# GpSimd's additions between its weight splits, another order on TensorE, and VectorE rounding expert 0's half chunks

## What was changed

On GpSimd, the split of expert 2 moves ahead of the second layer norm's `invert` calls and is done like those of experts 0 and 1 in pieces of 128 columns (`EARLY` = 3); GpSimd rounds it itself. The additions of experts 1, 2 and 3 move between the splits: after the split of expert 5, 6 and 7 each one expert is added. SP's loads are shifted by one expert to match. For expert 0's half chunks VectorE rounds (`tensor_copy`) and subtracts, and ScalarE's rounding goes; TensorE waits for VectorE's count there. On TensorE the 7 and 5 fillers become 13 in front, the context's spectra move ahead of the `open_projection` calls, `values(1)` moves up behind `correlations(0)`, and the two `add_residual` calls move up, each ahead of a `weight_spectra`. ScalarE's list follows suit.

```diff
-FILL_FIRST, FILL_SECOND = 7, 5
+FILL = 13
...
-        LEAD_BY_SCALAR = 2
+        LEAD_BY_SCALAR, EARLY = 2, 3
...
-        SPLITS = [2 * (H // PIECE if e < LEAD_BY_SCALAR else 1) for e in range(E)]
+        SPLITS = [2 * (H // PIECE if e < EARLY else 1) for e in range(E)]
...
-            for e in range(RING + LEAD_BY_SCALAR):
+            for e in range(RING + EARLY):
                 load_expert(e)
...
-                if e >= 1 and e + RING + LEAD_BY_SCALAR - 1 < E:
-                    load_expert(e + RING + LEAD_BY_SCALAR - 1)
+                if e >= 1 and e + RING + EARLY - 1 < E:
+                    load_expert(e + RING + EARLY - 1)
...
+            def lead(e, k):
+
+                gp.tensor_copy(weh[:, e, k, :], we_sb[:, e % RING, k, :]).then_inc(lead_p, 1)
+                gp.wait_ge(lead_p, 2 * (e - LEAD_BY_SCALAR) + k + 1)
+
+            for e in range(LEAD_BY_SCALAR, EARLY):
+                gp.wait_ge(in_we[e], 16)
+                for k in range(2):
+                    lead(e, k)
+                    rest(e, k)
             invert(1, 0)
             invert(1, 1)
             gp.wait_ge(route_ok, 1)
-            for e in range(LEAD_BY_SCALAR, E):
...
-            for e in range(1, E - 1):
+            def add_expert(e):
                 for half in range(2):
                     gp.wait_ge(scaled_ok, 2 * e + half + 1)
                     gp.tensor_tensor(acc[:, half, :], acc[:, half, :], scaled[:, half, :], ALU.add).then_inc(acc_ok, 1)
...
+            for e in range(EARLY, E):
+                gp.wait_ge(in_we[e], 16)
+                for k in range(2):
+                    lead(e, k)
+                    gp.tensor_tensor(wel[:, e, k, :], we_sb[:, e % RING, k, :], weh[:, e, k, :].bitcast(F32),
+                                     ALU.subtract).then_inc(we_split, 1)
+                if e >= 5:
+                    add_expert(e - 4)
+            for e in range(E - 4, E - 1):
+                add_expert(e)
...
             def chunk(n, halves):
                 gelu(n, halves)
-                lead_of_hidden(n, halves)
+                if n >= HC:
+                    lead_of_hidden(n, halves)
...
+            normalise(x_sb, 0, 1)
             x_spectra(0)
-            normalise(x_sb, 0, 1)
...
             exponentials(0)
+            take(v_proj, 0, vf, 0, v_ok, 1)
             weights_turned(0)
             lead(1, 0)
+            exponentials(1)
             lead(1, 1)
-            exponentials(1)
-            take(v_proj, 0, vf, 0, v_ok, 1)
...
             def rest_of_hidden(n, halves):
                 last = halves.stop - 1
-                ve.wait_ge(hid_hi, unit(n, last))
+                if n < HC:
+                    ve.wait_ge(gelu_ok, unit(n, last))
+                    if n >= SLOTS:
+                        ve.wait_ge(y_expert, unit(n - SLOTS, last))
+                    ve.tensor_copy(hidh[:, n % SLOTS, halves, :], hid[:, n % 2, halves, :]).then_inc(hid_hi_v, 1)
+                    ve.wait_ge(hid_hi_v, unit(n, last))
+                else:
+                    ve.wait_ge(hid_hi, unit(n, last) - 2 * HC)
...
             pe.wait_ge(warm_ok, 1)
-            keep_busy(FILL_FIRST, 3)
+            keep_busy(FILL, 3)
+            context_spectra(0)
+            context_spectra(1)
             pe.wait_ge(dc_ok, 1)
             pe.wait_ge(in_rows, 16)
             for half in range(2):
                 open_projection(0, 6, half)
                 open_projection(1, 4, half)
-            keep_busy(FILL_SECOND, 3)
-            context_spectra(0)
-            context_spectra(1)
             x_spectra(0)
...
             correlations(0)
+            values(1)
             head_sums(1)
             weights_turned(0)
             correlations(1)
+            add_residual(0)
             weight_spectra(0)
-            values(1)
             repeated(0)
             weights_turned(1)
-            add_residual(0)
+            add_residual(1)
             weight_spectra(1)
             output_products(0)
             repeated(1)
             attention(0)
-            add_residual(1)
```

More of the change, by code:

```diff
@@ L197, in build @@
         h_mm, gelu_ok, hid_hi, hid_ok = sem("hidden_products"), sem("gelu_done"), sem("hidden_lead"), sem("hidden_split")
+        hid_hi_v = sem("hidden_lead_by_vector")
         x2t_mm, x2t_ok, x2_in = sem("x2_turned"), sem("x2_turned_in_sbuf"), sem("x2_in_the_sum")
@@ L449, in _ @@
             normalise(x2, 1, 1)
-            lead_of_hidden(1, HALF[0])
             gelu(2, HALF[0])
             lead_of_tokens(1)
-            lead_of_hidden(2, HALF[0])
             chunk(3, HALF[0])
@@ L861, in project @@
                 for k, (w, t) in enumerate(operands):
-                    pe.wait_ge(hid_ok if k == 2 else hid_hi, unit(n, last))
+                    if k == 2:
+                        pe.wait_ge(hid_ok, unit(n, last))
+                    elif n < HC:
+                        pe.wait_ge(hid_hi_v, unit(n, last))
+                    else:
+                        pe.wait_ge(hid_hi, unit(n, last) - 2 * HC)
                     for half in range(halves.start, halves.stop):
```

## The program it belongs to

```python
# part 1: x + tanh(g0) * autocorrelation(layernorm(x), ctx, ctx)
K, V = K[:, :, :Lq, :], V[:, :, :Lq, :]
corr = irfft(rfft(Q) * conj(rfft(K)), n=56)       # per head, over positions
w, idx = top_k(corr.mean(-1), 4); w = softmax(w)  # 4 shifts for each head
out = sum_k w[k] * roll(V, -idx[k]) ; out = out @ Wo + bo
# part 2: x + tanh(g1) * experts(layernorm(x))
logits = xf @ Wr + br                             # 8 experts, 2 chosen per token
weights = softmax(where(logits >= second largest, logits, -inf))
h = gelu(einsum('td,edh->eth', xf, W1) + b1)      # 128 -> 512 in each expert
expert_out = einsum('eth,ehd->etd', h, W2) + b2   # 512 -> 128
out = einsum('etd,te->td', expert_out, weights)
```

## Where the time went without the edit

| what | us |
|---|---|
| median of 3 runs | 135.31 (135.04 to 135.76) |
| profiled execution, device time | 134.32 |
| its span in the trace | 132.5 |
| PE busy, PEld busy | 116.3, 95.6 |
| DVE, ACT, POOL busy | 82.8, 82.9, 65.7 |

### One profiled run, no edit

The page is one execution under the profiler, slowest core; times in us unless marked ns, Lnnn a source line. Parts: engine busy times, 40 slices in busy tenths (PEclk is TensorE's granted clock), DMA queues, the critical chain, the costliest instruction groups (busy, mean ns, idle before and its releaser), DMA issues.

```text
span 132.5 us, 1688 instructions
## 1 busy us (share of the span) xinstructions
PE 116.3 (88%) x560; PEld 95.6 (72%) x560; DVE 82.8 (62%) x163; ACT 82.9 (63%) x117; POOL 65.7 (50%) x68
## 2 busy tenths in 40 slices
PE   6399997999789999999999990199999999999960
PEld 2079545544579898999999980189999999999950
DVE  1650285666668788658798400789765765765992
ACT  3023867442659996978878850156877877877910
POOL 3169047900330007999999999897330330330710
PEclk9977998569999999999999999658999999999998
DMA  3995001440000000495736000021040040000003
GB/s 83 288 366 228 0 0 16 147 161 0 0 0 0 2 5 0 101 315 185 265 116 196 3 0 0 2 95 43 0 138 0 7 137 1 0 0 0 0 2 139
DMA packets 3865, 10.08 MB, mean 76 GB/s; under 512 B 728, under 2 KB 1096, under 8 KB 3856
## 3 DMA queue, kind: packets, MB, share of 16 engines
q1 hardware_dynamic: 3152, 9.43, 21.2%
q10 hardware_dynamic: 672, 0.55, 1.4%
q0 software_dynamic: 32, 0.00, 0.0%
HBM read 9.49 MB, written 0.49 MB: 75 GB/s over the span
## 4 chain that ended last, share of the span: by engine, by line
PE 48%; POOL 26%; ACT 9%; DVE 7%; DMA 4%; issue 3%; DVEq 0%; POOLq 0%
PE bank L864 17%; PE bank L839 15%; POOL wel L320 14%; POOL weh L318 9%; DMA rows_sb<-in_bias_rows 4%; PE bank L710 3%; ACT prod L402 3%; PE bank L731 2%; ACT hidh L410 2%; PE bank L773 2%; PE bank L787 2%; POOL cf L326 1%; PE bank L706 1%; PE bank L780 1%; PE bank L702 1%
## 5 line engine op out<-in xcount | busy, mean ns | idle before, releaser
L583 DVE TENSOR_TENSOR hidl<-prod,hidh 128x896 fp32r<-128x896 f32 (+1 forms) x37 | 46.3, 1257 | 18.2 <-ACT hidh L410 18.2
L402 ACT ACTIVATE prod<-bank,col_sb 128x896 f32<-128x896 f32 (+1 forms) x37 | 33.5, 906 | 21.0 <-PE bank L839 13.7
L410 ACT CAST hidh<-prod 128x896 fp32r<-128x896 f32 (+1 forms) x37 | 31.1, 841 | 1.1
L326 POOL TENSOR_TENSOR cf<-cf,kf 128x448 f32<-128x448 f32 x12 | 16.9, 1415 | 24.6 <-DVE kf L627 24.5
L864 PE MATMUL bank<-hidl,weh 128*128 128x448 f32 x64 | 19.8, 378 | 6.0 <-DVE hidl L583 6.0
L839 PE MATMUL bank<-xth,weh 128*128 128x448 f32 x64 | 19.8, 378 | 0.0
L864 PE MATMUL bank<-hidh,weh 128*128 128x448 f32 x64 | 19.5, 374 | 0.0
L839 PE MATMUL bank<-xtl,weh 128*128 128x448 f32 x64 | 19.5, 373 | 0.0
L839 PE MATMUL bank<-xth,wel 128*128 128x448 f32 x64 | 19.5, 373 | 0.0
L864 PE MATMUL bank<-hidh,wel 128*128 128x448 f32 x64 | 19.4, 373 | 0.0
L320 POOL TENSOR_TENSOR wel<-we_sb,weh 128x512 fp32r<-128x512 f32 x12 | 18.4, 1532 | 1.0
(11 more groups left out here) (111 smaller groups left out, 118.6 us busy)
## 6 DMA issues: line engine op xcount, KB each, us to landing
we_sb<-in_w_experts SPq DMA_DIRECT2D x8, 512.0 KB, 4.4
route_b<-route_scratch SPq DMA_DIRECT2D x8, 448.0 KB, 3.9
out<-vf SPq DMA_DIRECT2D x2, 224.0 KB, 1.9
tb<-in_tab_b SPq DMA_DIRECT2D x1, 297.0 KB, 6.9
ta_c<-in_tab_ctx SPq DMA_DIRECT2D x1, 274.8 KB, 4.9
wa_sb<-in_w_attn SPq DMA_DIRECT2D x1, 256.0 KB, 5.5
x_sb<-in_x ACTq DMA_DIRECT2D x1, 224.0 KB, 4.0
x_sb<-in_x SPq DMA_DIRECT2D x1, 224.0 KB, 3.7
```

What stands on the lines that cost most here:

```text
L326: gp.tensor_tensor(acc[:, half, :], acc[:, half, :], scaled[:, half, :], ALU.add).then_inc(acc_ok, 1)
L402: act.activation(hid[:, n % 2, halves, :], bank[:, 2 * (n % 2):2 * (n % 2) + 2, 0:TOK][:, halves, :], ACT.Gelu, bias=col_sb[:, P_B1 + n:P_ ...
L410: act.copy(hidh[:, n % SLOTS, halves, :], hid[:, n % 2, halves, :]).then_inc(hid_hi, 1)
L583: ve.tensor_tensor(hidl[:, n % SLOTS, halves, :], hid[:, n % 2, halves, :], hidh[:, n % SLOTS, halves, :].bitcast(F32), ALU.subtract).then ...
```

## Timing with the edit

New time over old: 0.915, so faster.

The changed kernel's median is 123.37 us (122.86 to 131.06, four executions) against 135.18 us (133.57 to 135.76, four) beside it: a ratio of 0.915 [0.9042, 0.9259]. The forecast was 125.2 with a range of 123.2 to 128.2. Single executions of all these kernels are some microseconds longer at a lower mean granted clock (here 131.06 us at 0.921, against 123.46 at 0.986); ratios leave those out.

The account below looks back on a forecast made before the run. TensorE bounds the kernel from 38.8 us, apart from a hole from 79.7; part 1 is a chain through all engines. Terms -8.4 - 2.5 - 0.5 + 0 + 1.3 = -10.1 take 135.31 to 125.2 us, range 123.2 to 128.2.

Parts of the forecast that it names:

- Additions between splits: GpSimd's additions placed between its splits close TensorE's hole and the low clock after it: -8.4 us.
- done before VectorE wants to take expert 2: Condition for the -8.4: GpSimd's addition of expert 1 ends at 65.6, against VectorE's take at 73.4, 7.8 us early.
- rival D: GpSimd's splits slow beside VectorE, from 3.9 us per half split, so the hole stays: 136.9 us, chance 0.03.
- Start of TensorE: Fillers and context's spectra in front let TensorE's x spectra start at 9.7 in place of 12.18: -2.5 us.
- Order of the dense products: TensorE in part 1: moving `values(1)` and the two `add_residual` calls saves 0.5 us.
- I lean to the full clock: Dense order in part 1: -0.8 at full clock, +1.0 if it falls; full clock favoured but not wholly, so -0.5.
- Rival A: Part 1 (up to 38.8 us) keeps its slow clock, short matmuls still standing between dense ones: 127.2 us, chance 0.20.
- 1.0 in place of 3.0: Under a slow part 1 clock, the start gives 1.0 us of gain in place of 3.0.
- Expert 2's split ahead of `invert`: On GpSimd, the early split just fits before `invert` is due at 31.3: 0 us, at most +1.3.
- VectorE's rounding: Expert 0's half chunks: VectorE's copies, 0.48 us each, delay the routes and make TensorE wait at `turn_routes`: +1.3 us.
- Rival B: VectorE's copy is short, 0.34 to 0.39 us, TensorE waits 0.3 to 0.7: 124.2 to 124.6 us, chance 0.15.
- The sign that the prediction names: For VectorE's rounding: TensorE idle about 1 us before `turn_routes`; no idle there would mean too much was charged.

Follow-up runs that it names:

- experiment 1: Kernel before with only the additions of experts 1, 2 and 3 moved behind the splits of experts 5, 6 and 7: 126.92 us, 0.9416.
- experiment 5: Changed kernel with `values(1)` and the two residual products back in their old places: 123.13 us, 0.9146; on a third chip 124.11 us, 0.9189.
- experiment 9: Changed kernel with old dense order, ScalarE's rounding of expert 0 and expert 2 split after the routes; additions stay between splits: 123.08 us, 0.9094.
- experiment 7: Changed kernel with the dense products in their old places and ScalarE rounding expert 0's half chunks again: 122.59 us, 0.9101.
- experiment 3: Changed kernel with ScalarE rounding expert 0's half chunks again, run on two chips: 124.05 us, 0.9133, and 123.84 us, 0.916.
- experiment 6: Changed kernel with ScalarE's rounding again, plus 3 fillers ahead of the first repeated product and 5 ahead of the second half's output products: 124.84 us, 0.924.
- experiments 2 and 4: The first: changed kernel, all additions behind the last split again, 130.61 us. The second: kernel before with only part 1's new order, 133.36 us.

## Looking back

### Why the prediction was right, and where it failed

**Additions between splits, -8.4: right.** Behind `turn_routes` the changed kernel won 9.0 us, and the additions alone 8.1 (experiment 1). The step "done before VectorE wants to take expert 2" held with 5 us in hand, not the forecast's 7.8, because six half splits took 65.72 - 48.73 = 17.0 us (2.83 each where 2.63 was taken) and the addition 2.01 where the earlier trace rows has 1.12. The mean of 2.63 was over all twelve, the last of which ran while VectorE stood; the first six took 16.8 us in the kernel before too, the seventh starting here:

```profile
67.25 1.48 POOL L318 CAST weh<-we_sb 128x512 fp32r<-128x512 f32 x1
```

The addition of the earlier trace rows also ran while VectorE stood; now VectorE subtracts beside it. The Trainium skill's "GPSIMD Engine Reference", section "Key points", says that GpSimd contends for SBUF with VectorE instructions that have two SBUF inputs. The trace agrees in kind (2.01 against 1.12 us), far from rival D's 3.9 us for a half split. That the clock needs no separate repair was right too: with the stop gone it stays at 1.00. The other 0.6 us of the 9.0 is the pace described in the last section, which no term of the sum has and which differed between two profiles of experiment 5's kernel: luck, as far as the runs show.

**Start of TensorE, -2.5: right.** The x spectra began at 9.42 (9.7 was taken, -2.8 in place of -2.5). The reason held: no wait for the bias rows, clock 1.00 from 8.5 to 12 us. Every profile with this order has them at 9.2 to 9.8; the old order has them at 12.18, and at 13.98 in experiment 1.

**Order of the dense products, -0.5: this step failed.** From the x spectra to the first hidden product is 26.84 us after and 38.80 - 12.18 = 26.62 before, +0.2. Undone, it takes 35.47 - 9.55 = 25.92: the order costs some 0.9 us in these executions, 1.3 by the ratios of experiment 5, 0.9 to 1.7 at equal clock by its table. Two things went wrong in the working. "I lean to the full clock, since the stretch before 22 us gains two dense products" was wrong: the clock fell to 0.50 after 20 us all the same, in all profiles of the new order but one. And the sum was wrong even at full clock, where it has -0.8: the one profile whose clock did not fall takes 26.42, only 0.2 less than before. The sum counted the moved products as equal pieces of one queue. The residual product of the first half went ahead of weight spectra 0, on which the next chain hangs, and put it 1.4 us later or more (21.29 and 22.41 against 19.92), while `values(1)` left a place where TensorE, as the 0.87 us ahead of 22.59 shows, now waits. Rival A had the clock alone for a cause; its 2.0 us is more than the ratios show. Nor does its 1.0 in place of 3.0 follow from the two terms, which with the order at the low clock give -2.5 + 1.0 = -1.5, and with both at their slow ends -0.8 + 1.0 = +0.2.

**Expert 2's split ahead of `invert`, 0: right.** 1.24 us of idle time ahead of `invert` remain. What the split brings is within the noise (experiment 9).

**VectorE's rounding, +1.3: right in kind, too large.** Expert 0's stage grew by 0.64 against before and by 0.52 against the same kernel without it. The mis-sized term is the copy: 0.387 us, not 0.48, and seven copies of 0.09 less are the missing 0.65. Rival B's size was the true one. The sign that the prediction names, TensorE idle about 1 us before `turn_routes`, did not come. TensorE loses its time earlier, where its product waits for VectorE's copy of the second chunk (40.26 + 0.39 = 40.65):

```profile
39.89 0.45 PE L862 MATMUL bank<-xth,weh 128*128 128x448 f32 x1
40.26 0.39 DVE L600 CAST hidh<-prod 128x448 fp32r<-128x448 f32 x1
40.70 0.47 PE L892 MATMUL bank<-hidh,weh 128*128 128x448 f32 x1
...
43.16 0.36 PE L862 MATMUL bank<-xth,weh 128*128 128x448 f32 x1
```

The two hidden products are 3.27 us apart; in the kernel before the same two are at 42.44 and 45.15, 2.71 apart. So 0.56 of the 0.64 us fall here, and the rest ahead of `turn_routes`, which starts as soon as the routes are there (48.72). By the Trainium skill's "VectorE: DVE Perf Modes", section "Mode 2×_2P", the copy was an estimated 0.39, and the trace agrees; the middle of two rows that measured other things was the worse guide.

Together: the copy takes 0.65 off the sum, the start 0.3 and the pace 0.6, and the order adds 0.7; that makes -10.9 out of -10.1. The right total owes a little to errors of both signs. It also owes something to the execution: the median of 123.37 is just inside the range's lower end of 123.2, and on another chip the same kernel's median was 126.09. The change's last two parts, dense order and VectorE's rounding, work against it: without them experiment 7's kernel has the lowest median here.

### What to carry to other kernels

Look for an instruction that hands a buffer back and stands in an in-order queue behind work that is due later; putting it where its reader needs it was worth 8.1 of 132.5 us with no operation made cheaper. Count a moved product by what hangs on the instruction that it is moved ahead of, not by its own time. Where the granted clock changes inside a latency-bound stage, compare stages between marks and repeat the kernel: single executions differ there by more than the edit.

### What the runs showed of the hardware

Part 1's clock fell in all of the fourteen profiles but one (experiment 3's first) and for different lengths. Eight fillers of 512 columns in that stage neither shortened nor prevented it, but they stood behind its fall (experiment 6).

In part 2 the same matmuls ran at two paces at a granted clock of 1.00: from one chunk's hidden product to the next is 2.43 us or 2.48. Group of one operand's products in the last 38 us (min, median, max ns, first and last start), in the kernel before and in experiment 7's:

```profile
L864 PE MATMUL bank<-hidl,weh x34: 366/369/374, 90.4 to 127.8; 128*128 128x448 f32 x34
```

```profile
L881 PE MATMUL bank<-hidl,weh x34: 362/365/429, 79.4 to 116.2; 128*128 128x448 f32 x34
```

The same 34 products stretch over 37.4 us and over 36.8. The pace isn't the kernel's. Before ran at 2.43 up to its hole and at 2.48 behind it. Experiments 1 and 9 went over to 2.48 at the take where TensorE lost its 0.2 us. Experiment 5's kernel ran at 2.48 from `turn_routes` on, and on the third chip at 2.43 throughout. Its first profile, with 2.48 us between the two starts:

```profile
50.55 0.58 PE L862 MATMUL bank<-xth,weh 128*128 128x448 f32 x2
53.03 0.57 PE L862 MATMUL bank<-xth,weh 128*128 128x448 f32 x2
```

In these four profiles the slower pace begins at a break in the stream of these products, and it stays to the end. But the stops of experiments 2 and 4 were followed by the faster one, so the cause stays open.
